# Order of the steps between the expert stage and the last stage of a two-layer gated transformer kernel

### Which function is being tuned?

```python
# x: (4, 1024, 256), ctx: (4, 77, 256); float32
x = x + tanh(g_xattn[0]) * masked_attention(layernorm(x), ctx, ctx, mask)
x = x + tanh(g_ffn[0])   * moe(layernorm(x))      # 8 experts of 256, top 2 of them, + shared(x)
#   shared(x) = (silu(x @ ws1.T + bs1) * (x @ ws3.T + bs3)) @ ws2.T + bs2          512 hidden
n = layernorm(x)
scores = (n @ Wq + bq) @ (ctx @ Wk + bk).T / 4
attn = softmax(scores, axis=1)                    # over the queries
x = x + tanh(g_xattn[1]) * (tile(attn @ (ctx @ Wv + bv), 16) @ Wo + bo)
n = layernorm(x)
x = x + tanh(g_ffn[1])   * ((silu(n @ wg.T) * (n @ wu.T)) @ wd.T)                  # 768 hidden
```

### What does the change do?

All four engines' lists are reordered between the late groups and the loop. GpSimd clears the padding of `attnT` ahead of the first `rstd3`, not behind the second, and no longer splits `gather(1, 1)`. ScalarE does `norm3(0)` around `late_high(1, 0)`, not around `late_high(1, 2)`, and `softmax3(0)` one step earlier. TensorE moves `t3(0)`, `t3(1)`, `scores3(0)` and `out3(0)`, no longer splits the last `late_down` around `t4(0)`, and in `up3` with m = 0 waits for the low part ahead of all eight matmuls, where before it did the four of the high part first. VectorE's list is laid out anew. No work is added or left out.

```diff
--- before.py
+++ after.py
@@ -618,18 +618,16 @@
                 pool.wait_ge(sem(f"tile_out{s}"), 16 * len(range(s, NT, 4)))
             gather(0, 0, range(GT))
             gather(0, 1, range(GT))
+            pool.memset(attnT[64:96, :, :], 0.0).then_inc(sem("attn_pad"), 1)
+            pool.wait_ge(sem("attn_pad"), 1)
+            pool.memset(attnT[96:97, :, :], 1.0).then_inc(sem("attn_pad"), 1)
+            pool.wait_ge(sem("attn_pad"), 2)
             rstd3(0, 0, "n3_done")
             gather(1, 0, range(3))
             rstd3(0, 1, "n3_done")
             gather(1, 0, range(3, GT))
-            pool.wait_ge(sem("rstd0"), NG + 2)
-            pool.memset(attnT[64:96, :, :], 0.0).then_inc(sem("attn_pad"), 1)
-            pool.wait_ge(sem("attn_pad"), 1)
-            pool.memset(attnT[96:97, :, :], 1.0).then_inc(sem("attn_pad"), 1)
-            gather(1, 1, range(2))
-            pool.wait_ge(sem("attn_pad"), 2)
+            gather(1, 1, range(GT))
             rstd3(0, 2, "n3_done")
-            gather(1, 1, range(2, GT))
             gather(2, 0, range(1))
             rstd3(1, 0, "n4_done")
             gather(2, 0, range(1, 2))
@@ -980,24 +978,24 @@
             late_high(0, 3)
 
             late_silu(1, 0)
+            norm3(0, range(2))
             late_high(1, 0)
+            norm3(0, range(2, GT))
             late_silu(1, 1)
             late_high(1, 1)
             late_silu(1, 2)
-            norm3(0, range(2))
             late_high(1, 2)
-            norm3(0, range(2, GT))
             late_silu(1, 3)
             late_high(1, 3)
             copy_n3(0)
             norm3(1)
+            copy_n3(1)
 
             late_silu(2, 0)
-            copy_n3(1)
             late_high(2, 0)
+            softmax3(0)
             late_silu(2, 1)
             late_high(2, 1)
-            softmax3(0)
             late_silu(2, 2)
             late_high(2, 2)
             late_silu(2, 3)
@@ -1407,8 +1405,8 @@
                         last = three(o, wsh[:, c, s], wsl[:, c, s], lnT[v][0][:, k, :], lnT[v][1][:, k, :], k == 0, k == KD - 1)
                 last.then_inc(sem("u_done"), 1)
 
-            def late_down(v, lo, hi, tiles=range(GT)):
-                down(NG + v, lo, hi, lhh, lhl, tiles, 0 if v else 4)
+            def late_down(v, lo, hi):
+                down(NG + v, lo, hi, lhh, lhl, range(GT), 0 if v else 4)
 
 
             def t3(u):
@@ -1454,19 +1452,16 @@
                     else:
                         pe.wait_ge(sem("shared_done"), pairs(NG) + 2 * NL - 1 + m)
                     if m == 0:
+                        pe.wait_ge(sem("n4Tl_done"), KD * (b * GB + c + 1))
                         pe.wait_ge(sem("n4Th_done"), KD * (b * GB + c + 1))
                 else:
                     pe.wait_ge(sem("g3_done"), n - 1)
-                if m == 0:
-                    order = [(q, w, k) for q in range(2) for w in range(2) for k in range(KD)]
-                else:
-                    order = [(q, w, k) for w in range(2) for k in range(KD) for q in range(2)]
-                for q, w, k in order:
-                    if m == 0 and (q, w, k) == (1, 0, 0):
-                        pe.wait_ge(sem("n4Tl_done"), KD * (b * GB + c + 1))
-                    wt, part = (wgv, wuv)[w], (n4Th, n4Tl)[q]
-                    last = mm(bank[:, 2 * (m % 2) + w, :], wt[:, k, m * P:(m + 1) * P], part[c][:, k, :],
-                              start=(q == 0 and k == 0), stop=(q == 1 and k == KD - 1))
+                for w, wt in enumerate((wgv, wuv)):
+                    o = bank[:, 2 * (m % 2) + w, :]
+                    for k in range(KD):
+                        s = wt[:, k, m * P:(m + 1) * P]
+                        mm(o, s, n4Th[c][:, k, :], start=(k == 0), stop=False)
+                        last = mm(o, s, n4Tl[c][:, k, :], start=False, stop=(k == KD - 1))
                 last.then_inc(sem("u3_done"), 1)
 
             def down3(b, c, last_part):
@@ -1502,25 +1497,24 @@
 
             for m in range(MS):
                 late_up(1, m)
-            late_down(1, 0, 2)
             pe.wait_ge(sem("xTl_done"), NT)
             t3(0)
+            late_down(1, 0, 2)
             late_down(1, 2, MS)
-
-            late_up(2, 0)
             pe.wait_ge(sem("y_done"), NT)
             t3(1)
-            late_up(2, 1)
+
+            late_up(2, 0)
             pe.wait_ge(sem("l1_back"), 64)
             scores3(0)
+            late_up(2, 1)
             late_up(2, 2)
-            late_up(2, 3)
             pe.wait_ge(sem("attn_pad"), 2)
             out3(0)
+            late_up(2, 3)
             late_down(2, 0, 2)
-            late_down(2, 2, MS, range(2))
+            late_down(2, 2, MS)
             t4(0)
-            late_down(2, 2, MS, range(2, GT))
             pe.wait_ge(sem("wint_in"), 48)
             for b in range(B):
                 nxt = b + 1 < B
@@ -2012,50 +2006,52 @@
                 late_low(0, m)
             x2(0)
             late_out(0, 0)
+            stats3(0)
+            late_out(0, 1)
+
             late_hidden(1, 0)
-            late_out(0, 1)
-            stats3(0)
+            shift3(0, 0)
+            x2(1, (0,))
+            late_low(1, 0)
             late_hidden(1, 1)
-            late_low(1, 0)
+            x2(1, (1,))
             late_low(1, 1)
-            shift3(0, 0)
             late_hidden(1, 2)
-            x2(1, (0,))
+            stats3(1)
+            late_low(1, 2)
             late_hidden(1, 3)
-            late_low(1, 2)
             late_low(1, 3)
-            x2(1, (1,))
-            stats3(1)
+            shift3(0, 1)
             late_out(1, 0)
             late_out(1, 1)
-            shift3(0, 1)
-
+
+            x2(2)
+            stats3(2)
             late_hidden(2, 0)
             late_low(2, 0)
-            x2(2)
-            late_hidden(2, 1)
-            stats3(2)
-            late_low(2, 1)
             dve.wait_ge(sem("l1_back"), 64)
             score_max(0)
+            x2(3, (0,))
             scaled_values(0)
+            late_hidden(2, 1)
+            late_low(2, 1)
             late_hidden(2, 2)
-            late_low(2, 2)
-            late_hidden(2, 3)
-            shift3(0, 2)
-            late_low(2, 3)
             residual3(0)
             stats4(0)
             x3_read(0)
+            late_low(2, 2)
+            late_hidden(2, 3)
             residual3(1)
+            late_low(2, 3)
             shift3(1, 0)
             stats4(1)
             x3_read(1)
             late_out(2, 0)
+            late_out(2, 1)
+            shift3(0, 2)
+            shift3(1, 1)
             n4_low(0)
-            late_out(2, 1)
-            shift3(1, 1)
-            x2(3, (0,))
+            x2(3, (1,))
             for b in range(B):
                 nxt, more = b + 1 < B, b + 2 < B
                 u = (b + 1) * GB
@@ -2064,7 +2060,7 @@
                 hidden3(b, 0, 0)
                 if b == 0:
                     n4_low(1)
-                if nxt:
+                elif nxt:
                     x2(u + 1, (1,))
                 hidden3(b, 0, 1)
                 low3(b, 0, 0)
```

### What did one profiled run look like?

How to read it: one execution, slowest core, us unless ns; L and a number is a source line. 1 busy time by engine, 2 the same in 40 slices (tenths; PEclk the granted TensorE clock), 3 DMA queues, 4 the chain that set the end, 5 groups by cost and what they waited for, 6 DMA issues and landing times.

```text
span 647.9 us, 12714 instructions
## 1 busy us (share of the span) xinstructions
PE 607.4 (94%) x3588; PEld 499.5 (77%) x3588; DVE 444.6 (69%) x1318; ACT 363.0 (56%) x804; POOL 243.5 (38%) x309
## 2 busy tenths in 40 slices
PE   7889999959999999999999999999779999999997
PEld 6777787747777888888888887877657767877886
DVE  5778887766674666666666663667777787867755
ACT  4477887757543455555555543344654674674633
POOL 3126544554262335223232235775453633100000
PEclk9799999998998999999999999999999999999999
DMA  7426544573176933333333317552111421100000
GB/s 202 141 82 213 187 160 151 196 240 108 46 268 187 330 121 102 105 106 107 107 99 108 106 58 255 161 197 66 32 50 50 125 87 50 49 2 33 32 33 34
DMA packets 46340, 77.53 MB, mean 120 GB/s; under 512 B 7543, under 2 KB 31298, under 8 KB 46018
## 3 DMA queue, kind: packets, MB, share of 16 engines
q1 hardware_dynamic: 38930, 57.57, 27.3%
q0 software_dynamic: 7344, 19.14, 8.9%
HBM read 44.52 MB, written 32.17 MB: 118 GB/s over the span
## 4 chain that ended last, share of the span: by engine, by line
PE 56%; DVE 14%; ACT 9%; issue 8%; POOL 6%; DMA 4%; SPq 2%; ACTq 0%; POOLq 0%; DVEq 0%
PE bank L1104 11%; PE bank L1106 10%; PE bank L1105 10%; PE bank L1468 5%; POOL yr L599 4%; PE bank L1489 3%; PE bank L1490 3%; PE bank L1330 2%; PE bank L1321 2%; DVE xa L1888 2%; PE bank L1090 2%; PE bank L1428 2%; DVE sl L1966 2%; DVE st L1897 1%; ACT sl L948 1%
## 5 line engine op out<-in xcount | busy, mean ns | idle before, releaser
L557 POOL TENSOR_TENSOR yg<-yg,b 128x256 f32<-128x256 f32 x71 | 52.0, 732 | 116.4 <-ACT yg L674 116.4
L1849 DVE TENSOR_TENSOR hb<-bank,b 128x512 f32<-128x512 f32 x71 | 49.1, 692 | 59.8 <-PE bank L1106 59.5
L517 POOL DMA_INDIRECT rows_by_expert<-n,pos x64 | 65.7, 1026 | 58.4 <-DVE pos L1717 41.8
L1468 PE MATMUL bank<-n4Th,wint 128*128 128x512 f32 x192 | 74.5, 409 | 5.2 <-DVE sl L1966 3.8
L599 POOL DMA_INDIRECT yr<-expert_out,out_row x64 | 66.6, 1041 | 21.9 <-issue 17.0
L674 ACT ACTIVATE hTh<-bank 128x256 fp32r<-128x256 f32 x71 | 27.3, 384 | 82.2 <-PE bank L1330 82.2
L1468 PE MATMUL bank<-n4Tl,wint 128*128 128x512 f32 x192 | 71.9, 395 | 0.0
L674 ACT ACTIVATE g3h<-sl 128x512 fp32r<-128x512 f32 x60 | 37.8, 631 | 44.4 <-DVE sl L1966 34.3
L1104 PE MATMUL bank<-w13h,xTh 128*128 x142 | 57.0, 401 | 0.2 <-DVE xTl L1856 0.2
L1106 PE MATMUL bank<-w13h,xTl 128*128 x142 | 56.4, 397 | 0.0
L1105 PE MATMUL bank<-w13l,xTh 128*128 x142 | 56.3, 397 | 0.0
(11 more groups left out here) (265 smaller groups left out, 1780.0 us busy)
## 6 DMA issues: line engine op xcount, KB each, us to landing
xg<-rows_by_expert SPq DMA_DIRECT2D x71, 128.0 KB, 2.1
expert_out<-yg SPq DMA_DIRECT2D x71, 128.0 KB, 1.7
stage<-in_wexp SPq DMA_DIRECT2D x24, 256.0 KB, 3.8
xin<-in_x SPq DMA_DIRECT2D x8, 512.0 KB, 4.8
x_shared<-x SPq DMA_DIRECT2D x8, 512.0 KB, 2.9
xa<-x_shared SPq DMA_DIRECT2D x4, 1024.0 KB, 7.7
out<-ost SPq DMA_DIRECT2D x8, 512.0 KB, 2.6
wint<-in_wint POOLq DMA_DIRECT2D x3, 768.0 KB, 11.8
```

The costliest lines, as they stand in the source:

```text
L517: pool.indirect_dma_start(out=xs, out_offset=bass.IndirectOffsetOnAxis(ap=pos[p][:, k, j:j + 1], axis=0), in_=n2[p][:, j, :], in_offset=No ...
L557: pool.tensor_tensor(yg[s], yg[s], b2[:, bass.ds(e, 1), :].rearrange("p a d -> p (a d)"), ALU.add)\
L1468: last = mm(bank[:, 2 * (m % 2) + w, :], wt[:, k, m * P:(m + 1) * P], part[c][:, k, :], start=(q == 0 and k == 0), stop=(q == 1 and k == K ...
L1849: tt(hb[p], bank[:, p, :], b13[:, bass.ds(e, 1), :].rearrange("p a n -> p (a n)"), ALU.add)\
```

### How long did it take before?

| what | us |
|---|---|
| median of 3 runs | 649.58 (647.67 to 651.31) |
| the profiled execution's own time / its span | 649.58 / 647.9 |
| busy: TensorE, VectorE, ScalarE, GpSimd | 607.4, 444.6, 363.0, 243.5 |
| TensorE busy, 400 to 420 us and 420 to 440 us | 19.99 and 18.53 of 20 |
| TensorE busy, 440 to 465 us and 465 to 490 us | 20.54 and 21.03 of 25 |
| TensorE waits after 440 us: for a normalized tile ahead of `t4` / for VectorE's product in the up projection | 3.6 (2 waits) / 3.8 (7 waits) |
| one `late_silu` / `late_hidden` / `late_high` / `late_low` | 0.69 / 0.75 / 0.63 / 0.69 |
| `x2` of a group, both parts / `stats3` of a group | 3.25 / 1.7 |

### Faster or slower?

New time over old: 1.0085, so slower.

The changed kernel takes 654.47 us (median of 9 runs, 652.51 to 656.7) against 648.63 us (9 runs, 646.15 to 651.31): a ratio of 1.0085, 95% interval 1.0061 to 1.0109, or 5.8 us slower. The profiled execution has a span of 650.9 us; before it had 647.9.

The account below looks back on a forecast made before the run. The prediction took TensorE to bound the kernel, busy 19.99 of 20 us from 400 to 420 us. It summed 8.4 us lost in late group 1 less 3.5 given back to 4.9, forecasting 654.5 us, between 650.5 and 659.

Parts of the forecast that it names:

- The main cause: Late group 1: `norm3(0)` and `shift3(0, 0)`, moved ahead, wait for the first `rstd3`, behind sixteen gathers and two memsets.
- The start of `late_up(1, 3)`: Late group 1 on TensorE: waits for `late_hidden(1, 1)`, done at about 424.9; before it began at 416.46; 8.4 us lost.
- The step that failed: TensorE's wait ahead of `late_up(1, 3)`: counted as 8.4 us lost, with no term for a lower clock behind it.
- What comes back: From late group 1 to `up3(0, 0, 1)`: filled waits, less new ones, give back 3.5 us in all.
- a few tenths in the loop: Start of the loop: four additions that leave it save a few tenths of a us.
- The waits for `norm4`: Late group 2 on TensorE: moving `out3(0)` and `t4(0)` fills these waits of 3.6 us.
- the 1.0 us wait in `late_down(1)`: Late group 1 on TensorE: `late_down(1)` held a wait of 1.0 us before, which goes.
- wait longer for the softmax: At `out3(0)`, moved ahead of `late_up(2, 3)`: a longer wait, about 1 us together with that of `up3(0, 0, 0)`.
- The wait for the low part ahead of `up3(0, 0, 0)`: Last stage's up projection: low part comes behind `late_out(2, 1)`; about 1 us together with the longer wait of `out3(0)`.
- The sum: Whole kernel: 8.4 us lost less 3.5 given back is 4.9 us, so 654.5 us.

### Why was the prediction right, and where terms of its sum were not?

The time was forecast at 654.5 us and measured at 654.47, 5.8 us over before (ratio 1.0085, 1.0061 to 1.0109). The cause that it named is the one measured. Its sum left out a term of 2.4 us, what the clock costs behind the long wait, and put three others wrong by 0.7 to 1 us each; these errors cancel in part.

**The main cause, as forecast.** The new order puts `norm3(0)` ahead of `late_high(1, 0)` on ScalarE and `shift3(0, 0)` ahead of `late_hidden(1, 1)` on VectorE. Both wait for a square root that GpSimd reaches only behind sixteen gathers and, now, two memsets of 0.95 us. TensorE, which bounds this stretch, then stands still for 0.89 and 6.36 us in late group 1, in the profile of the changed kernel. This order of late group 1, put alone into the kernel before, made it 9.5 us slower (658.31 us, ratio 1.0156), with the same 6.36 us wait. Taken out of the changed kernel, together with the place of the first part of `x2(3)`, it left 649.64 us against 649.01 before (ratio 0.9996, 0.9965 to 1.0028). Taken out by itself it won nothing (656.94 us), since a second wait of 5.41 us came up ahead of `out3(0)`. It had been hidden by the first: in the changed order the sums of group 3, `x2(3)`, stand ahead of the scaled values that `out3(0)` reads, and they wait for GpSimd's gathers. This second chain isn't in the prediction.

**The start of `late_up(1, 3)`: about right.** The prediction summed the chain of memsets, norms, `late_high`, silu and product to 8.4 us lost; measured from the first matmul of late group 0 it is 7.7. GpSimd was through its sixteen gathers 0.5 us earlier than in the profile before (memsets at 26.8 us after that matmul, where the square root had stood at 27.4). With GpSimd's list alone put back, its memsets behind the second `rstd3`, the wait fell from 6.36 to 4.36 us, the 2.0 us that two memsets take.

**The step that failed: what the wait costs behind its end.** The prediction counted the idle time and nothing of the clock. Behind the 6.36 us wait the granted clock was 0.50, and `late_up(1, 3)` took 5.28 us instead of 2.74: 2.5 us more (2.4 counted to the start of the next instruction, which before stood 0.15 us behind the step). Behind a wait of 2.2 us in front of the first up projection of the last stage it was 0.54, and eight matmuls took 3.29 us, against 2.1 before. With 26 matmuls on the identity filling the long wait and no dependency changed, the same step ran at 1.00 in 2.8 us and the kernel took 651.98 us (3.0 over before, not 5.8; by the profiles 1.7 us were won). The Trainium skill, in "TensorE: Matmul & The Clock Gate", section "HAM oscillation — how this bites in real kernels", describes this: a wait in which the array does nothing brings the engine's clock down to half, and the matmuls behind the wait start slow. The trace agrees, with 0.50 at `late_up(1, 3)`. Not every wait did it: behind one of 2.10 us, in the kernel before, the clock stayed at 1.00.

**What comes back: right in kind, spread otherwise.** The forecast was 3.5 us given back by the start of `up3(0, 0, 1)`, the second step of the last stage's up projection, and a few tenths in the loop behind it. The waits for `norm4` did vanish, all 3.6 us, as forecast, and so did the 1.0 us wait in `late_down(1)`. `out3(0)` was said to wait longer for the softmax; its 0.8 us wait of before is gone in the changed kernel. The wait for the low part ahead of `up3(0, 0, 0)`, put at 1 us together with it, costs 2.2 us, and 1.2 more by the slow clock behind it. Of the 10.1 us lost by the end of `late_up(1, 3)`, 2.6 had come back by `up3(0, 0, 1)`, not 3.5. Then 1.3 more came in the loop, not a few tenths: there TensorE's waits for VectorE's product in the up projection fell from 3.8 us to 2.9. That fits the four additions that have left the loop's start, and no run moved these alone; the other 0.4 us isn't traced.

**The sum.** Forecast: 8.4 lost, 3.5 back, 4.9 us in all. In the profiles: 7.7 and 2.4 lost, 3.9 back, 6.2 us. The clock that was left out is partly cancelled by the smaller first term and by what came back in the loop. The medians differ by 5.8 us, 0.9 more than forecast. The time itself was met within 0.03 us only because the forecast started from a median of 649.58 us (3 runs), while nine runs of the kernel before gave 648.63, 0.95 less: that agreement is luck.

**What stays open.** The parts of the change outside late group 1 and `x2(3)` were not told apart. Together they lie within 2.3 us of no effect. ScalarE's and VectorE's order in late group 1 were only changed together; in the changed kernel VectorE, with the shift behind it, still waits 0.86 us for ScalarE's silu ahead of `late_hidden(1, 1)`, so ScalarE's list ends last there. Late group 1 put back with GpSimd's list as changed wasn't run. But with the 26 matmuls in the wait, where that list is the changed one, `out3(0)` couldn't begin before 58.8 us after late group 0, and with late group 1 put back TensorE was ready for it at 54.1: so an estimate is that 4.7 of the 5.4 us would be waited there all the same.

### What carries over to other kernels?

When engines run fixed lists, price a moved step by the slowest thing that it waits for, and then follow what stands behind it in the same list: here a norm held the copy and the silu which the bounding engine's next step needed, while its own result was needed only later. Keep a step that hangs on a slow engine behind those that feed the bounding one. The Trainium skill says of the matmul engine in "Perfetto Trace Analysis", section "Optimization Strategies": "When the matmul engine is idle waiting for other engines to finish their work, optimize those engines that are blocking the critical path to keep the matmul engine going". The trace agrees: 9.5 us came from late group 1's order alone.

When you put a part of a reordering back, look for the wait that the first one hid, and for lists that were made for each other. With late group 1 alone put back the kernel took 656.94 us, with the sums of group 3 out of the way as well 649.64. GpSimd's old list under the other engines' new ones took 657.49 us, where all the new lists took 654.47 and all the old ones 648.63: its last gathers of group 3 stand behind a wait for VectorE's statistics, and in the new order `out3(0)` hangs on them. Add to a long wait of TensorE the slow matmuls behind it; here they were 2.5 us on 6.4.

### What did the runs show of the hardware that was not expected?

- The granted clock was 0.55 behind a wait of 5.4 us and 0.50 behind 6.4 us. Behind the wait of 4.4 us it fell a little later, to 0.54 from 422 to 425 us. It stayed at 1.00 behind a wait of 0.6 us, and in the kernel before behind those of 2.10 and 1.54 us ahead of `t4`.
- Behind waits of some 2 us it differed from profile to profile. Behind the 2.21 us ahead of `up3(0, 0, 0)` it was 0.54 in the changed kernel and 0.53 with the 26 matmuls in the long wait, but 1.00 with late group 1 alone put back and with GpSimd's list alone put back. Behind the 2.07 us ahead of `t3(0)` it was 1.00 with late group 1 alone put back; with the sums of group 3 also moved it was 0.50 for 10 us, and 60 matmuls took 12.54 us instead of 8.41.
- A 128x128 float32 matmul on the identity is recorded as two instructions and takes 0.226 us (11.77 us for 52), while a transpose of the same shape takes 0.11 us (0.87 us for 8).
- At the full clock `late_up` takes 2.8 us whether the DMA engines move 38 or 415 GB/s beside it.
